# A two-layer decoder on one core: score rows made once and spread by DMA, inverses of 16x16 halves by columns on GpSimd, and full-height tails in the first experts' down product

## The chip, the cores and the metric

The kernel runs on one core of one Trainium2 chip. The metric is the device time of one launch in microseconds; it counts everything from the loads of the inputs to the last store. The names of the engines are those of the profile: PE (TensorE, matrix products and transposes), DVE (VectorE), ACT (ScalarE), POOL (GpSimd) and SP (the engine that here only issues DMAs and waits).

## The reference

Two decoder layers over 4 sequences of 256 tokens with 256 features. Each has an attention, a cross attention whose scores alone are returned or fed on, and a mixture of experts. Two parts matter here. The first experts, 16 of them, 4 per token, with a hidden size of 448, which is three times 128 and a rest of 64:

```python
logits = xf @ gate_inp.T
topv, topi = jax.lax.top_k(logits, K)                       # K = 4 of E = 16
w = jax.nn.softmax(topv, axis=-1)
u = jnp.einsum('nc,ehc->neh', xf, W_up)
g = jnp.einsum('nc,ehc->neh', xf, W_gate)
h = jax.nn.silu(g) * u
y = jnp.einsum('neh,ech,ne->nc', h, W_down, dense_w)
```

And the attention of the second layer, 16 heads of 16 features, which solves a triangular system per head:

```python
q, k = _rope(q, k)
s = jnp.einsum('bihd,bjhd->bhij', k, k) * scale             # strictly lower part
p = softmax of s over j < i                                 # row 0 is zero
A = p * beta[..., None] + eye(T)
u = solve_triangular(A, v, lower=True)
sc = jnp.einsum('bihd,bjhd->bhij', q, k) * scale            # causal
o = jnp.einsum('bhij,bhjd->bihd', softmax(sc), u)
return o @ Wo
```

## The kernel before

The program is a row of blocks; at the end of each, all engines meet in a barrier. Inside a block each engine runs its own instructions in the order in which they are written, and they wait for each other by semaphores. There is no scheduler: the loops of each engine's function are its order.

**experts0** (lines 760 to 1094). Tokens are sorted by expert into 47 blocks of 128 rows. Per block POOL gathers the rows (L839), PE transposes them and multiplies with the gate and up weights (L898), DVE and ACT make h, PE turns h into PSUM bank 5 (L910; its fourth piece has 64 rows), ACT copies it to `ht` in two instructions (L957, L958), and PE multiplies with the down weights in four pieces (L919). The fourth piece has 64 rows (`H0R`), the three others 128. Each of these float32 matmuls shows as two in the trace. ACT scales the result by the routing weight (L966) and POOL adds it into DRAM by an indirect DMA (L847). The weights of four experts lie in a ring; SP fetches the next when one is free.

**The projection block** of the second attention (L1187 to L1232). For each of 8 tiles of 128 tokens PE makes q, k, v and beta in PSUM (L93), with a ring of four pairs of banks; DVE multiplies with the rotation tables (L1225 to L1227), POOL adds the two products into `qk` (L1192), and ACT copies v and beta.

**The attention block** (from L1288). Iteration `it` works at three batches at once: scores, maxima and exponentials of batch `it` ("front"), inverse and solve of batch `it - 1` ("back"), attention and output of batch `it - 2` ("done"). An iteration has 16 pairs of heads `n`: eight of the k-k scores, then eight of the q-k scores. In a pair PE writes the scores of two heads (L1397, L1399, and the mask at L1404), DVE takes the row maxima (L1625), ACT exponentiates (L1555), PE transposes the result of the pair before (L1418), and ACT copies that out (L1571).

A score product is made exact by splitting q and k into a high and a low part. The left and right operands stand in 48 rows per head (high, high, low of the left against high, low, high of the right). These rows are the *slots*: ahead of each batch ACT writes high parts (L1540), POOL writes low parts (L1298), PE transposes the 48 pieces (L1382) and ACT copies them into `lt` (L1579). These 48 transposes stand ahead of the pairs of an iteration:

```python
for it in range(B + 2):
    for f in range(12):
        if front < B:
            turn_slots(front, f)
    for n in range(PAIRS1):
        ...
```

The solve works with 32x32 blocks on the diagonal, which are inverted first. POOL copies them out of the exponentials (L1310), they go through DRAM so that each block lies in one partition, and POOL scales them by the row factors (L1324, semaphore `scaled`). DVE then inverts 128 blocks at once: 15 *D* steps for the two 16x16 halves, 5 *W* and 4 *Y* steps for the block below them, each a multiply and a reduce (L1672, L1673). The order is a table: D in pairs 12 to 15 and at the start of the next iteration, W and the first two Y there too (`IN_TURNS`), the last two Y in pairs 0 and 1. The inverses go through DRAM (`dy`, L1362) into `xtri` (L1368), and the eight steps of the solve (`SOLVE`) stand in pairs 6 to 13: a product with the parts already solved, DVE's right side, a product with the inverse (L1464), and DVE's copy into `u`. The v rows are loaded by 16 DMAs (L1334) at the start of the block, and DVE waits for them ahead of its first maxima.

## Time and profile before

| what | us |
|---|---|
| median of 3 runs (lowest, highest) | 1130.79 (1128.73, 1132.91) |
| the profiled execution | 1129.13 |
| its span, first to last instruction | 1127.4 |
| PE busy in the span | 878.9 (78%) |
| DVE busy | 701.3 (62%) |
| ACT busy | 447.1 (40%) |
| POOL busy | 336.3 (30%) |

The shares are averages over stages with different limits, so the stages have to be looked at apart. In the trace the blocks of the first experts run from 191 to 477 us, the projection block from 510.8 to 533.2, the attention block from there to 883.5, and the cross attention and the second experts fill the rest. Times in the rows below are microseconds from the start of the span, and an engine is busy only while an instruction runs, not while it waits. The mean granted clock of PE over the span was 0.815 of its full speed.

### The profile page before, as it was taken

What the parts mean: (1) busy time and instruction counts of PE and PEld (TensorE: products, weight loads), DVE (VectorE), ACT (ScalarE), POOL (GpSimd) and SP (SyncE); (2) the same over time, 40 slices, a digit from 0 to 9 for tenths busy, and PEclk for the clock granted to TensorE, in tenths of its full rate; (3) what the DMA queues carried; (4) which work ended last, traced back from release to release, by engine and by line L of the source; (5) the groups of instructions that cost most, each with busy time, mean ns of one, the idle gap of its engine ahead of it and who ended that gap; (6) DMA issues with size and microseconds to landing.
All of it is one profiled execution on the core that took longest, in us unless ns stands there. A gap on an engine that the chain in (4) does not pass through costs nothing. (4 is left out here: it accounts for less than half of the span.)

```text
span 1127.4 us, 20346 instructions
## 1 busy us (share of the span) xinstructions
PE 878.9 (78%) x6850; PEld 593.3 (53%) x6863; DVE 701.3 (62%) x1719; ACT 447.1 (40%) x1265; POOL 336.3 (30%) x490
## 2 busy tenths in 40 slices
PE   8898523999999999907786988988955302799997
PEld 4698411566666666506564765765734202455554
DVE  3477786444344444144249577695786597788887
ACT  2443231333333333302776766766510111344544
POOL 0100101344444444344332313214100371244442
PEclk9999756999999999958656558669565756799999
DMA  4000450465455422220310301201201301133341
GB/s 141 6 1 1 132 196 18 108 176 142 113 127 128 113 44 44 34 82 2 36 40 1 58 23 39 41 2 39 42 26 15 103 0 43 56 126 126 126 126 51
DMA packets 104971, 76.76 MB, mean 68 GB/s; under 512 B 69014, under 2 KB 93846, under 8 KB 104630
## 3 DMA queue, kind: packets, MB, share of 16 engines
q1 hardware_dynamic: 95862, 62.94, 19.9%
q0 software_dynamic: 9024, 12.71, 6.5%
q8 instruction: 51, 0.84, 0.3%
q14 instruction: 34, 0.28, 0.1%
HBM read 59.56 MB, written 14.95 MB: 66 GB/s over the span
## 5 line engine op out<-in xcount | busy, mean ns | idle before, releaser
L898 PE MATMUL ps<-e_w,e_xgt 128*128 x376 | 163.4, 558 | 1.4 <-ACT e_xgt L948 1.4
L1555 ACT ACTIVATE a_e<-ps,a_nmax 128x128 f32<-128x128 f32 (+1 forms) x256 | 104.7, 423 | 76.0 <-DVE a_nmax L1625 75.5
L264 PE MATMUL ps<-ident,xn 128*128 128x128 f32 x96 | 23.1, 404 | 118.9 <-DVE xn L246 111.1
L1625 DVE TENSOR_REDUCE a_nmax<-ps 128x2 f32<-128x256 f32 (+1 forms) x128 | 65.3, 552 | 76.1 <-PE ps L1404 59.1
L1418 PE MATMUL ps<-ident,a_e 128*128 128x128 f32 x384 | 87.4, 392 | 29.9 <-ACT a_et L1571 19.8
L1051 DVE COPY e_id_back<-ps 128x2 f32<-128x2 f32 x47 | 7.5, 159 | 150.0 <-PE ps L877 150.0
L919 PE MATMUL ps<-e_w,e_ht 128*128 (+1 forms) x376 | 98.4, 392 | 0.8 <-ACT e_ht L958 0.8
L1857 POOL TENSOR_TENSOR e_wb<-e_staged,one 128x768 bf16<-128x768 f32 x48 | 72.1, 1504 | 88.6 <-PE ps L1950 88.6
L847 POOL DMA_INDIRECT e_total<-e_y,e_ids x47 | 75.5, 1607 | 70.8 <-ACT e_y L966 52.4
L839 POOL DMA_INDIRECT e_xg<-e_rows,e_ids x47 | 48.0, 1022 | 152.8 <-DVE e_ids L1054 122.5
L898 PEld LDWEIGHTS ps<-e_w,e_xgt 128*128 128x128 f32 x376 | 64.8, 192 | 53.4 <-issue 53.4
L1996 ACT ACTIVATE e_sg<-ps 128x512 bf16<-128x512 f32 x96 | 57.4, 598 | 76.7 <-PE ps L1966 65.5
L1418 PEld LDWEIGHTS ps<-ident,a_e 128*128 128x128 f32 x384 | 65.7, 203 | 37.5 <-ACT a_e L1555 35.8
L264 PEld LDWEIGHTS ps<-ident,xn 128*128 128x128 f32 x96 | 16.4, 202 | 125.5 <-DVE xn L246 122.4
L1310 POOL COPY a_dg<-a_e 32x64 f32<-32x64 f32 x256 | 53.7, 236 | 76.5 <-ACT a_e L1555 70.8
L2022 DVE TENSOR_TENSOR e_sw<-ps,e_sg 128x512 f32<-128x512 f32 x96 | 66.2, 690 | 15.1 <-ACT e_sg L1996 11.7
L919 PEld LDWEIGHTS ps<-e_w,e_ht 128*128 128x128 f32 (+1 forms) x376 | 63.8, 189 | 22.1 <-issue 17.0
L2028 DVE TENSOR_TENSOR e_h<-ps,e_sw 128x512 bf16<-128x512 f32 x96 | 66.3, 691 | 7.6
L1950 PE MATMUL ps<-e_wb,e_h 128*128 128x256 bf16 x392 | 58.7, 273 | 1.1 <-DVE e_h L2028 1.1
L1974 PE MATMUL ps<-e_xb,e_wb 128*128 128x512 bf16 x192 | 57.2, 380 | 1.8 <-DVE e_sw L2022 1.8
L1571 ACT ACTIVATE a_et<-ps 128x384 f32<-128x384 f32 x128 | 57.0, 508 | 3.3 <-PE ps L1418 2.7
L1043 DVE SCALAR_TENSOR_TENSOR e_hits<-e_lanes,e_place 128x1024 f16<-128x1024 f32 x47 | 57.1, 1216 | 0.2
(264 smaller groups left out, 1794.8 us busy)
## 6 DMA issues: line engine op xcount, KB each, us to landing
e_staged<-in_e_w SPq DMA_DIRECT2D x48, 384.0 KB, 3.0
e_w<-in_e_gate SPq DMA_DIRECT2D x16, 384.0 KB, 3.4
e_w<-in_e_up SPq DMA_DIRECT2D x16, 384.0 KB, 5.0
e_w<-in_e_down SPq DMA_DIRECT2D x16, 384.0 KB, 5.1
a_de<-a_dg SPq DMA_DIRECT2D x16, 128.0 KB, 3.2
a_blk<-a_de SPq DMA_DIRECT2D x4, 512.0 KB, 3.8
a_dy<-a_inv SPq DMA_DIRECT2D x4, 512.0 KB, 2.6
a_xtri<-a_dy SPq DMA_DIRECT2D x16, 128.0 KB, 3.7
```

The lines of the kernel that those rows point to most:

```text
L847: pool.indirect_dma_start(out=tables.total[:, :], out_offset=bass.IndirectOffsetOnAxis(ap=ids[:, b:b + 1], axis=0), in_=y[:, b % 2, :], in ...
L898: last = pe.matmul(k.ps[:, 2 * (b % 2) + m, 0:H0], xgt[:, b % 2, c, :], w[:, bass.ds(expert_of[b] % W0RING, 1), at:at + H0].rearrange("p a ...
L919: last = pe.matmul(k.ps[:, 4, 0:C], ht[0:n, b % 2, q, :], w[0:n, bass.ds(expert_of[b] % W0RING, 1), at:at + C].rearrange("p a n -> p (a n) ...
L1418: last = pe.transpose(k.ps[:, 4 + i, g * P:(g + 1) * P], e[:, at % 2, i, g * P:(g + 1) * P], k.ident[:])
L1555: last = act.activation(e[:, at % 2, i, cols], bank[:, cols], ACT.Exp, bias=nmax[:, kind, head + i, t:t + 1], accum_out=den[:, kind, b % 2 ...
L1625: dve.tensor_reduce(nmax[:, kind, head:head + 2, t], pair[:, :, cols], AX.X, ALU.max, negate=True)\
L1857: pool.tensor_tensor(self.w[:, j, :], self.staged[:, j, :], self.k.one[:].broadcast_to([P, WCOLS]), ALU.mult)\
L1950: last = pe.matmul(k.ps[:, 4 + t // 2, (t % 2) * C:(t % 2 + 1) * C], h[hj][:, t * P:(t + 1) * P], w[:, j, 2 * C:3 * C], start=False, stop= ...
L1974: last = pe.matmul(ring(2), w[:, j, C + c * P:C + (c + 1) * P], xb[:, c, tok], start=c == 0, stop=c == KC - 1)
L1996: act.activation(sg[:, half, :], k.ps[:, (3 * n) % 4, :], ACT.Silu).then_inc(silu_done, 1)
L2022: dve.tensor_tensor(sw[:, half, :], k.ps[:, (3 * n + 1) % 4, :], sg[:, half, :], ALU.mult)\
L2028: dve.tensor_tensor(h[j % 2][:, tok], k.ps[:, (3 * n + 2) % 4, :], sw[:, half, :], ALU.mult)\
```

## The change

In experts0 the fourth down matmul has 128 rows as the others. The rows that it adds are zeros: POOL clears that part of the weight ring once, ahead of the first fetch, and DVE clears PSUM bank 5 at the start of the block; ACT copies all of `ht` in one instruction.

In the second attention the slots are gone. POOL writes the rotated q and k of a tile in an order in which one transpose holds a feature and a pair of heads; PE transposes each tile in the projection block (`turn_tile`, with a ring of three pairs of banks for the projection), ACT copies the high parts, DVE subtracts for the low ones, and SP writes both to DRAM (`dqk`). From there `spread_slots` brings them into the 48-row form of `lt` by 18 DMAs per batch, for the first two batches in the projection block, for the third and fourth in the attention block. `lt` has two buffers. The transposes, copies and low parts ahead of each batch are removed. v is kept in another order, so that its DMAs move longer runs, and DVE waits for it at the first right side.

The D steps are replaced by `invert_diagonal` on POOL: one subtraction and 14 times a multiply and a subtract, column by column, after the scaling. W and Y stay on DVE and stand in pairs 0 to 5 of the next iteration; the solve stands in pairs 7 to 14.

```diff
+        sp.wait_ge(self.tail_set, 1)
...
+        pool.memset(self.w[:, :, 2 * KC * H0 + H0T * C:], 0.0).then_inc(self.tail_set, 1)
...
-                        n, at = P if q < H0T else H0R, 2 * KC * H0 + q * C
-                        last = pe.matmul(k.ps[:, 4, 0:C], ht[0:n, b % 2, q, :],
-                                         w[0:n, bass.ds(expert_of[b] % W0RING, 1), at:at + C].rearrange("p a n -> p (a n)"),
+                        at = 2 * KC * H0 + q * C
+                        last = pe.matmul(k.ps[:, 4, 0:C], ht[:, b % 2, q, :],
+                                         w[:, bass.ds(expert_of[b] % W0RING, 1), at:at + C].rearrange("p a n -> p (a n)"),
                                          start=q == 0, stop=q == H0T)
...
+                pe.wait_ge(tail_zeroed, 1)
...
                 def out_h(b):
                     act.wait_ge(h_turned, b + 1)
-                    act.activation(ht[:, b % 2, 0:H0T, :].rearrange("p q s -> p (q s)"), k.ps[:, 5, 0:H0T * SLOTS], ACT.Copy)
-                    act.activation(ht[0:H0R, b % 2, H0T, :], k.ps[0:H0R, 5, H0T * SLOTS:(H0T + 1) * SLOTS], ACT.Copy)\
+                    act.activation(ht[:, b % 2, :, :].rearrange("p q s -> p (q s)"), k.ps[:, 5, :], ACT.Copy)\
                        .then_inc(ht_out, 1)
...
+                dve.memset(k.ps[:, 5, :], 0.0).then_inc(tail_zeroed, 1)
...
+        def spread_slots(sp, b):
+            sp.wait_ge(qk_out, 16 * 2 * (b + 1))
+            for m in range(3):
+                for a, part in enumerate((0, 1, 0) if m == RK else (0, 0, 1)):
+                    for i in range(2):
+                        first = SLOT * i + HD * a
+                        sp.dma_start(lt[b % 2][first:first + HD, m, :, :].bitcast(F32), dqk[b, part, :, :, min(m, 1), i, :])\
+                          .then_inc(slots_in[b % 2], 16)
...
+                @block.sync
+                def _(sp):
+                    for b in range(B):
+                        sp.wait_ge(low_out, TPB * (b + 1))
+                        for part in range(2):
+                            sp.dma_start(dqk[b, part].rearrange("d g x i s -> (d g) (x i s)"),
+                                         turned[b][part][:].bitcast(F32).rearrange("p x i s -> p (x i s)")).then_inc(qk_out, 16)
+                        if b < 2:
+                            spread_slots(sp, b)
+                    sp.wait_ge(qk_out, 16 * 2 * B)
...
-                        pool.tensor_tensor(qk[:, t, :, :, :].rearrange("p a h d -> p (a h) d"), ra[:, t % 2, :, :],
-                                           rb[:, t % 2, :, :], ALU.add).then_inc(rotated, 1)
+                        if t >= 2:
+                            pool.wait_ge(qk_turned, t - 1)
+                        by_pair = lambda x: x[:, t % 2, :, :].rearrange("p (x g i) d -> p x g i d", x=2, i=2)
+                        pool.tensor_tensor(qk[:, t % 2, :, :, :, :].rearrange("p x i d g -> p x g i d"), by_pair(ra), by_pair(rb),
+                                           ALU.add).then_inc(rotated, 1)
...
+                                last = split_matmul(pe, k.ps[:, 2 * (t % 3) + bank, 0:n],
...
+                    def turn_tile(t):
+                        pe.wait_ge(rotated, t + 1)
+                        if t >= 2:
+                            pe.wait_ge(low_out, t - 1)
+                        for x in range(2):
+                            for i in range(2):
+                                last = pe.transpose(k.ps[:, 6 + t % 2, (2 * x + i) * P:(2 * x + i + 1) * P],
+                                                    qk[:, t % 2, x, i, :, :].rearrange("p d g -> p (d g)"), k.ident[:])
+                        last.then_inc(qk_turned, 1)
...
+                    for t in range(TILES):
+                        project_tile(t)
+                        if t >= 1:
+                            turn_tile(t - 1)
+                    turn_tile(TILES - 1)
...
+                    def high(t):
+                        act.wait_ge(qk_turned, t + 1)
+                        act.activation(turned[t // TPB][0][:, :, :, t % TPB * P:(t % TPB + 1) * P].rearrange("p x i s -> p (x i) s"),
+                                       k.ps[:, 6 + t % 2, :].rearrange("p (a s) -> p a s", a=4), ACT.Copy).then_inc(high_out, 1)
...
+                        if t >= 1:
+                            high(t - 1)
+                    high(TILES - 1)
...
+                    def low(t):
+                        part = lambda n: turned[t // TPB][n][:, :, :, t % TPB * P:(t % TPB + 1) * P].rearrange("p x i s -> p (x i) s")
+                        dve.wait_ge(high_out, t + 1)
+                        dve.tensor_tensor(part(1), k.ps[:, 6 + t % 2, :].rearrange("p (a s) -> p a s", a=4),
+                                          part(0).bitcast(F32), ALU.subtract).then_inc(low_out, 1)
...
+                        if t >= 1:
+                            low(t - 1)
+                    low(TILES - 1)
...
-        STEPS = [("D", r, r + 1) for r in range(1, HB)]
-        STEPS += [("W", 0, 3), ("W", 3, 6), ("W", 6, 9), ("W", 9, 13), ("W", 13, 16)]
+        STEPS = [("W", 0, 3), ("W", 3, 6), ("W", 6, 9), ("W", 9, 13), ("W", 13, 16)]
         STEPS += [("Y", 0, 6), ("Y", 6, 10), ("Y", 10, 13), ("Y", 13, 16)]
 
 
-        OWN = {12: STEPS[0:5], 13: STEPS[5:8], 14: STEPS[8:10], 15: STEPS[10:12]}
-        IN_TURNS = STEPS[12:22]
-        BEFORE = {0: STEPS[22:23], 1: STEPS[23:24]}
-        SOLVE = {6 + s: s for s in range(BLOCKS1)}
+        BEFORE = {0: STEPS[0:2], 1: STEPS[2:4], 2: STEPS[4:6], 3: STEPS[6:7], 4: STEPS[7:8], 5: STEPS[8:9]}
+        SOLVE = {7 + s: s for s in range(BLOCKS1)}
...
+        def invert_diagonal(engine, link, terms, j):
+
+            if j == 0:
+                return engine.tensor_tensor(inv_d[:, :, :, 0:HB], eye[:].rearrange("p (o c) r -> p o c r", o=1).broadcast_to([P, 2, HB, HB]),
+                                            l_d[:, :, :, 0:HB].rearrange("p g r c -> p g c r"), ALU.subtract)
+            n = HB - 1 - j
+            terms = terms[:, 0:2 * j * n].rearrange("p (g c i) -> p g c i", g=2, c=j)
+            below = inv_d[:, :, 0:j, j + 1:HB]
+            link(engine.tensor_tensor(terms, inv_d[:, :, 0:j, j:j + 1].broadcast_to([P, 2, j, n]),
+                                      l_d[:, :, j + 1:HB, j:j + 1].rearrange("p g i o -> p g o i").broadcast_to([P, 2, j, n]), ALU.mult))
+            return engine.tensor_tensor(below, below, terms, ALU.subtract)
 
...
+                    pool.wait_ge(scaled, b + 1)
+                    if b >= 1:
+                        pool.wait_ge(dy_out, 16 * b)
+                    for j in range(HB - 1):
+                        last = invert_diagonal(pool, link, d_prod, j)
+                        if j < HB - 2:
+                            link(last)
+                        else:
+                            last.then_inc(d_done, 1)
+                    pool.wait_ge(d_done, b + 1)
...
                     for g in range(4):
-                        sp.dma_start(vq[BLOCK * g:BLOCK * (g + 1), q, :, :, :], v[BLOCK * q:BLOCK * (q + 1), :, g:HN:4, :]).then_inc(v_in, 16)
...
+                    if b + 2 < B:
+                        sp.wait_ge(scored, PAIRS1 * (b + 1))
+                        spread_slots(sp, b + 2)
...
-                def turn_slots(b, f):
...
-                    pe.wait_ge(slot_done, 3 * (TPB * b + t) + type_ + 1)
-                    for g in range(4):
-                        last = pe.transpose(k.ps[:, 4 + f % 2, g * P:(g + 1) * P],
-                                            slots[:, type_, :, :].rearrange("p h s -> p (h s)")
-                                            [:, (4 * part + g) * P:(4 * part + g + 1) * P], k.ident[:])
...
-                    left = lt[LK if kind == KK else LQ]
+                        pe.wait_ge(slots_in[b % 2], 16 * 18 * (b // 2 + 1))
...
-                    if 0 <= back < B:
-                        invert(back, IN_TURNS)
...
+                        if (kind, a) == ("W", 0):
+                            dve.wait_ge(d_done, b + 1)
...
+                        if b == 0:
+                            dve.wait_ge(v_in, 16 * 16)
...
-                        if front < B and n in OWN:
-                            invert(front, OWN[n])
```

The next rows are SP's order around the end of the projection block before (`a_vq` are the rows of v, `a_de` the diagonal blocks):

```order
L1160 DMA a_wo<-in_a_wo 128x2x256
L315 UNCONDITIONAL_BRANCH
L1330 UNCONDITIONAL_BRANCH [waits barrier_Pool_Activation_PE_DVE_SP_release]
L1334 DMA a_vq<-a_et 32x32x16 x16
L1339 DMA a_de<-a_dg 32x32x32 [waits a1_diag_out]
L1339 DMA a_de<-a_dg 32x32x32 x3
```

And after, from the second batch's writes on (the first batch's four rows ahead are the same); `a_dqk` is the copy in DRAM and `a_lt` the operands of the scores:

```order
L1216 DMA a_dqk<-a_qk 128x1024 [waits a1_low_out]
L1216 DMA a_dqk<-a_qk 128x1024
L1126 DMA a_lt<-a_dqk 16x8x256 [waits a1_qk_out]
L1126 DMA a_lt<-a_dqk 16x8x256 x17
L1216 DMA a_dqk<-a_qk 128x1024 [waits a1_low_out]
L1216 DMA a_dqk<-a_qk 128x1024
L1216 DMA a_dqk<-a_qk 128x1024 [waits a1_low_out]
L1216 DMA a_dqk<-a_qk 128x1024
L1210 UNCONDITIONAL_BRANCH [waits a1_qk_out]
L1408 UNCONDITIONAL_BRANCH [waits barrier_Pool_Activation_PE_DVE_SP_release]
L1412 DMA a_vq<-a_et 32x8x64 x16
```

SP, which issued nothing in that block, now issues 8 writes and 36 reads there, and it waits for the last writes ahead of the barrier.

POOL's order behind the scaling of a batch's blocks, before:

```order
L1324 TENSOR_TENSOR a_blk<-a_blk,a_s_blk 128x1024 [waits a1_s_in,a1_blk_in]
L1298 TENSOR_TENSOR a_slots<-a_qk,a_slots 128x16x16 [waits a1_slot_high] x6
L1310 COPY a_dg<-a_e 32x2x32 [waits a1_de_out,a1_exped]
L1310 COPY a_dg<-a_e 32x2x32 x7
L1310 COPY a_dg<-a_e 32x2x32 [waits a1_exped]
```

And after, with the 28 steps cut to the first three and the last (`a_inv` holds the inverses, `a_d_prod` the products of one column):

```order
L1395 TENSOR_TENSOR a_blk<-a_blk,a_s_blk 128x1024 [waits a1_s_in,a1_blk_in]
L1361 TENSOR_TENSOR a_inv<-a_eye,a_blk 128x2x16x16 [waits a1_scaled]
L1366 TENSOR_TENSOR a_d_prod<-a_inv,a_blk 128x28 [waits a1_d_step]
L1368 TENSOR_TENSOR a_inv<-a_inv,a_d_prod 128x2x14 [waits a1_d_step]
L1366 TENSOR_TENSOR a_d_prod<-a_inv,a_blk 128x52 [waits a1_d_step]
...
L1368 TENSOR_TENSOR a_inv<-a_inv,a_d_prod 128x2x14 [waits a1_d_step]
L1386 COPY a_dg<-a_e 32x2x32 [waits a1_de_out,a1_exped,a1_d_done]
L1386 COPY a_dg<-a_e 32x2x32 x7
```

The six low parts are gone; the subtraction and 28 chained steps stand between the scaling and the next batch's diagonal copies.

DVE's order at the last Y steps of a batch, before (`a_nmax` are the maxima of one pair of heads):

```order
L1672 TENSOR_TENSOR a_prod<-a_prod,a_inv 128x640 [waits a1_step]
L1673 TENSOR_REDUCE a_inv<-a_prod 128x16x4 [waits a1_step]
L1625 TENSOR_REDUCE a_nmax<-ps 128x2 [waits a1_scored,a1_step]
L1625 TENSOR_REDUCE a_nmax<-ps 128x2
L1672 TENSOR_TENSOR a_prod<-a_prod,a_inv 128x624
L1673 TENSOR_REDUCE a_inv<-a_prod 128x16x3 [waits a1_step]
L1625 TENSOR_REDUCE a_nmax<-ps 128x2 [waits a1_scored,a1_step]
L1625 TENSOR_REDUCE a_nmax<-ps 128x2
L1672 TENSOR_TENSOR a_prod<-a_prod,a_inv 128x768
L1673 TENSOR_REDUCE a_inv<-a_prod 128x16x3 [waits a1_step]
L1625 TENSOR_REDUCE a_nmax<-ps 128x2 [waits a1_scored]
L1625 TENSOR_REDUCE a_nmax<-ps 128x2
```

And after, from the first W step of a batch:

```order
L1692 TENSOR_TENSOR a_prod<-a_inv,a_blk 128x768 [waits a1_d_done]
L1693 TENSOR_REDUCE a_prod<-a_prod 128x48 [waits a1_step]
L1692 TENSOR_TENSOR a_prod<-a_inv,a_blk 128x624 [waits a1_step]
L1693 TENSOR_REDUCE a_prod<-a_prod 128x48 [waits a1_step]
L1655 TENSOR_REDUCE a_nmax<-ps 128x2 [waits a1_scored,a1_step]
L1655 TENSOR_REDUCE a_nmax<-ps 128x2
L1692 TENSOR_TENSOR a_prod<-a_inv,a_blk 128x480
L1693 TENSOR_REDUCE a_prod<-a_prod 128x48 [waits a1_step]
L1692 TENSOR_TENSOR a_prod<-a_inv,a_blk 128x448 [waits a1_step]
L1693 TENSOR_REDUCE a_prod<-a_prod 128x64 [waits a1_step]
L1655 TENSOR_REDUCE a_nmax<-ps 128x2 [waits a1_scored,a1_step]
```

Before, only the last two Y steps stood between maxima and the other steps ahead of all of them; now every W and Y step follows the maxima of a pair, and the first W waits for POOL's `d_done`.

## Rows read from the trace of the kernel before

**Rows 1.** Stretches: length, PE, PEld, DVE, ACT, POOL busy, PEclk, DMA share, GB/s.
```profile
191.00:477.00 286.00, 284.37 (x1383) 170.63 (x1384) 114.93 (x327) 92.71 (x234) 118.43 (x91) 0.99 0.45 101
601.00:611.60 10.60, 8.26 (x50) 6.40 (x52) 10.08 (x16) 8.35 (x16) 3.39 (x3) 0.83 0.00 1
673.20:684.80 11.60, 9.60 (x53) 7.10 (x51) 11.05 (x17) 8.91 (x17) 2.75 (x3) 0.72 0.01 1
```

**Rows 2.** Timeline, PE, experts0: start, us, line, matmuls, count.
```profile
301.88 1.67 PE L898 MATMUL ps<-e_w,e_xgt 128*128 x4
303.38 0.34 PE L877 MATMUL ps<-e_tokens,e_hits 128*128 128x2 f16 x8
...
303.84 2.09 PE L919 MATMUL ps<-e_w,e_ht 128*128 x8
305.86 1.77 PE L898 MATMUL ps<-e_w,e_xgt 128*128 x4
307.47 0.60 PE L910 MATMUL ps<-ident,e_h 128*128 128x128 f32 x4
...
309.87 2.09 PE L919 MATMUL ps<-e_w,e_ht 128*128 x8
```

**Rows 3.** Timeline, PE, 304.4 to 305.0: the full-height part alone.
```profile
304.06 1.24 PE L919 MATMUL ps<-e_w,e_ht 128*128 x5
```

**Rows 4.** PE by line and shape: busy us, mean ns, idle.
```profile
L919 PE MATMUL ps<-e_w,e_ht 128*128 x282 | 68.9, 381 | 0.8 <-ACT e_ht L958 0.8
```

**Rows 5.** Timeline, POOL, experts0: the scatter of a block, [idle before].
```profile
306.72 1.59 POOL L847 DMA_INDIRECT e_total<-e_y,e_ids  x1 [1.09 <-ACT e_y L966]
```

**Rows 6.** Timeline: second projected tile, and the first scores.
```profile
517.67 0.69 DVE L1225 TENSOR_TENSOR a_ra<-ps,a_tables 128x512 f32<-128x512 f32 x1 [1.18 <-PE ps L93]
519.10 1.29 POOL L1192 TENSOR_TENSOR a_qk<-a_ra,a_rb 128x512 f32<-128x512 f32 x1 [1.25 <-DVE a_rb L1227]
...
546.12 0.33 PE L1397 MATMUL ps<-a_lt 48*128 48x128 f32 x2 [0.69 <-ACT a_lt L1579]
```

**Rows 7.** Timeline, SP, attention1: DMA issues of the first batch.
```profile
583.39 10.07 SPq L1357 DMA_DIRECT2D a_share<-a_s_by_quarter  x16
620.27 0.34 SPq L1362 DMA_DIRECT2D a_dy<-a_inv  x1
622.91 3.37 SPq L1368 DMA_DIRECT2D a_xtri<-a_dy  x4
```

**Rows 8.** DMA issues by line: size, median us to landing.
```profile
a_xtri<-a_dy SPq DMA_DIRECT2D x16, 128.0 KB, 3.7
```

**Rows 9.** Timeline, PE, first hand-over between batches.
```profile
599.41 1.51 PE L1418 MATMUL ps<-ident,a_e 128*128 128x128 f32 x6 [1.99 <-ACT a_et L1571]
...
611.47 0.33 PE L1397 MATMUL ps<-a_lt 48*128 48x128 f32 x2 [0.78 <-ACT a_lt L1579]
```

**Rows 10.** Stretches, tile a_prod alone: DVE busy (count), PEclk, DMA, GB/s.
```profile
586.60:602.50 15.90, 10.92 (x30) 0.50 0.02 2
602.50:620.30 17.80, 15.27 (x18) 0.79 0.00 1
```

**Rows 11.** POOL by line and shape: busy us, mean ns, idle.
```profile
L656 POOL TENSOR_TENSOR e_gate_s<-e_gate_w,e_gate_s 128x32 fp32r<-128x32 f32 x1 | 0.3, 252 | 0.1
L380 POOL TENSOR_TENSOR x<-x,a_fcb 128x256 f32<-128x256 f32 x8 | 5.6, 737 | 40.6 <-DMA a_fcb<-in_a_fcb 40.6
```

**Rows 12.** Timeline, DVE and POOL, attention1: inverses.
```profile
586.68 0.67 DVE L1672 TENSOR_TENSOR a_prod<-a_inv,a_blk 128x2 f32<-128x2 f32 x1 [1.65 <-POOL a_blk L1324]
622.90 1.02 DVE L1625 TENSOR_REDUCE a_nmax<-ps 128x2 f32<-128x256 f32 x2 [1.73 <-PE ps L1404]
805.88 1.91 POOL L1324 TENSOR_TENSOR a_blk<-a_blk,a_s_blk 128x1024 f32<-128x1024 f32 x1 [14.83 <-DMA a_s_blk<-a_ds]
807.83 0.16 DVE L1672 TENSOR_TENSOR a_prod<-a_inv,a_blk 128x2 f32<-128x2 f32 x1
839.93 0.95 DVE L1673 TENSOR_REDUCE a_inv<-a_prod 128x48 f32<-128x768 f32 x1
```

More of the change, by code:

```diff
@@ L738, in prepare @@
         pool.wait_ge(const_set, 11)
-        pool.memset(self.steps[:, 0:1], -1.0).then_inc(const_set, 1)
         pool.affine_select(out=self.before[:], in_=self.before[:], compare_op=ALU.is_gt, fill=0.0, base=0,
@@ L1140, in attention1 @@
         inv = inv_pad[:, 0:BLOCK, :]
+        eye = tmp("eye", [P, BLOCK // 2, BLOCK // 2], F32)
         with ExitStack() as first:
@@ L1149, in attention1 @@
             bb = ft("bb", [P, HN], F32)
+            qk = ft("qk", [P, 2, 2, 2, HD, HN // 2], F32)
+            turned = [[ft(f"qk{b}{part}", [P, 2, 2, S], F32R) for part in range(2)] for b in range(B)]
             ra = ft("ra", [P, 2, 2 * HN, HD], F32)
@@ L1231, in _ @@
                                       ALU.add)
-        slots = tmp("slots", [P, 3, HN, SLOT], F32)
-        lt = [tmp(f"lt{m}", [P, GROUPS, S], F32R) for m in range(3)]
         nmax = tmp("nmax", [P, 2, HN, TPB], F32)
@@ L1396, in scores @@
                         bank = k.ps[:, 2 * (at % 2) + i, :]
[L1397 removed]
+                        pe.matmul(bank[:, 0:P], left[rows, g, 0:P], right[rows, g, 0:P], start=True, stop=False,
                                   skip_group_check=True)
[L1399 removed]
+                        pe.matmul(bank[:, P:E1COLS], left[rows, g, P:S], right[rows, g, 0:S], start=False, stop=False,
                                   skip_group_check=True)
@@ L1602, in _ @@
                             out_e(front, n - 1)
-                        if n == 11 and front + 1 < B:
-                            for type_ in range(3):
-                                slots_high(front + 1, 0, type_)
                         if n == 10:
```

125 lines of the change are left out of this document (36 added, 89 removed).

## The prediction

> **What bounds the kernel now.** I read the busy line and the slices of the page first, then the busy time by stretches, then timelines, then durations by line and shape. Two stretches bear on the change. In the first experts stage PE is busy 284.4 of 286.0 us at a granted clock of 0.99, which is the upper of its levels (2.4 GHz), while DVE is busy 115, ACT 93 and POOL 118 us [rows 1]: what PE saves there the span saves, until another chain is as long. A block of 128 rows takes PE 6.03 us, the distance from one group of down matmuls to the next (303.84 to 309.87) [rows 2]. In the attention (the four batches end at 884 us) no engine is full. The work runs in pairs of heads: scores on PE, maxima on DVE, exponentials on ACT, transposes on PE. Between batches the pipeline runs dry: the last transposes of a batch start at 599.41 and take 1.51, the first scores of the next start at 611.47 [rows 9], and in two such stretches, of 10.6 and 11.6 us, DVE is busy nearly throughout (10.1 and 11.1) beside PE's slot transposes; there is a third like them [rows 1].
>
> **Full tails.** The eight down matmuls hold PE from 303.84 to 305.86, 2.02 us [rows 2]. Five of full height show 1.24 us, of which one alone takes 0.38, so they follow each other every 0.215 us [rows 3, 4]; eight would take 1.72. So the two matmuls of 64 rows and the return to full height cost 0.30. The four gate and up matmuls behind them take 1.61 (305.86 to 307.47), the four elsewhere in the block 1.50 (301.88 to 303.38) [rows 2]: 0.10 more, of which I count all. 0.40 x 47 blocks = 18.8 us. The matmuls get no shorter by having 64 rows, and none longer by having 128, as the row of full ones says. DVE's new memset of 128x512 in PSUM is no dearer than the 128x512 product on PSUM of 0.69 [rows 6]; it stands ahead of the routing, and I charge 0.6. The weights' memset on POOL and the merged copy on ACT (93 of 286 us busy [rows 1]) lie beside other work. PE is full, so what is late next is POOL's scatter, which waits for ACT's y and takes 1.59 [rows 5]; POOL's 118 busy us leave it 2.4 a block at 5.6. **Full tails: -18.2**, bounds 0 and -20.
>
> **A later start of the attention.** First scores before: 546.12 [rows 6]. Now the score rows go by DRAM. The second tile is rotated at 519.10 + 1.29 = 520.4 [rows 6]; behind it PE finishes the third tile's projection, then makes four transposes (0.25 each, from six in 1.51 [rows 9]), ACT copies, DVE subtracts (0.69 for that size [rows 6]) behind its next rotation: about 523.8. Two 512 KB writes, with 2.64 us from issue to the dependent issue as for dy [rows 7], and the second's issue: 527.5. Eighteen issues follow on SP. No row shows this shape; the nearest are the shares, 16 in 10.07 (0.63), dy at 0.34 and xtri at 0.84 [rows 7]; I take 0.63: 11.3 us, 538.8. The second batch: two more writes and their landing behind queued packets, 4 us, 18 issues, 554. Then four writes and their landing, 5.5 us, which SP awaits ahead of the barrier that all engines wait for: 560. First scores 560.1: **+14**. At 0.34 it is +4 (packets then limit), at 0.84 +22.
>
> **Hand-overs.** The transposes of slots, their copies, ACT's high and POOL's low parts go, and so does DVE's wait there; the scores of the next batch follow the last transposes directly (599.41 + 1.51 = 600.9, before 611.47: 10.6 [rows 9]). Over three hand-overs this is three times the mean of the two stretches, 33.3 us [rows 1]: **-33**. What is late next is the e chain of the last pair, which remains in both. Bounds: -36 and -20, the latter if DVE or POOL holds the first pair of the batch. The spreads of batches 2 and 3 (18 issues, 11 us on SP) stand ahead of SP's wait for the inverse, which comes later.
>
> **Inverses.** On DVE the D steps were 30 instructions, 10.92 us busy [rows 10], mostly in the last four pairs of a batch. Ahead of the first, DVE waits 1.65 us for the scaled blocks [rows 12], with the next pair's maxima queued behind; that wait goes in the first batch, and with it some 1.1 of D that the pairs' idle time doesn't cover (my estimate, from 1.73 idle a pair): **-2.8**, bounds 0 and -8; in later batches nothing, since the solve paces the pairs. The W and Y steps, 15.27 us in 18 [rows 10], move from the dry stretch into pairs 0 to 5, 2.5 us each. A plain pair leaves DVE 1.73 us idle beside 1.02 of maxima [rows 12], every second one more: I charge 0.3 a pair over 18 pairs, **+5.4** (bounds 0 and 9).
>
> Then the last Y ends at pair 5 (before: pair 1) and the first solve stands at pair 7 (before: 6). From the end of the inverse dy takes 2.64, three xtri issues 2.5 [rows 7], and the last lands after at most 3.7 [rows 8]: about 8 us, and the wait is in PE's order, with the scores of later pairs queued behind it. Pairs at 3 us give it some 4 of cover: **+11** for three batches (bounds 0 and 18).
>
> POOL's D is one instruction of 512 elements and 28 of 28 to 112, each waiting for the one before. TENSOR_TENSORs of 128x32 took 252 ns, of 128x256 737 [rows 11]: 0.183 us and 2.16 ns an element. The 28 have 2,240 elements (2 x 2 x the sum of j(15 - j) for j from 1 to 14): 4.8 + 5.1 + 28 links of some 0.08 (a chained one shows 0.1 idle [rows 11]) + 1.3 for the first = 13.5. I take 14, bounds 10.9 (DVE's own [rows 10]) and 24 (every one at 737). It begins when the blocks are scaled, which ends right ahead of 586.68 in the first batch [rows 12]; DVE needs it after the maxima of the next batch's first pair, by these terms at 600.9 - 2.8 + 2.2 = 600.3: just in time, and with some 4 us in hand in the two batches after, whose last pairs are longer. So it costs nothing there. The next batch's diagonal copies stand behind it on POOL, and ACT's third exponentials wait for these; still covered at 14. In the last batch nothing covers it: before, from 805.88 + 1.91 = 807.8 to 840.9 (839.93 + 0.95) [rows 12] is 33.1; now 14 + the W and Y of 15.3 with their gaps, 16.4, = 30.4: **-2.6**.
>
> One rule speaks against this part. DVE's 128x2 product took 0.67 us at 586.68 while POOL worked, and 0.16 at 807.83 with POOL idle [rows 12]. The Trainium skill ("GPSIMD Engine Reference", section 8, Key points) says that GpSimd shares its SBUF interfaces with VectorE, with contention against DVE instructions with two SBUF inputs; these rows agree. Here DVE mostly reads PSUM while D runs, so the sum keeps 14. The same page (section 7, Performance pitfalls for Q7 kernels) states some 2.9 instead of 1.9 cycles an element for reads whose step is over 8 bytes; the multiplies read columns at a 128-byte stride, and by it D would be an estimated 1.8 us longer, which no row here shows.
>
> **The sum.** -18.2 + 14 - 33 - 2.8 + 5.4 + 11 - 2.6 = -26.2 on the profiled execution of 1129.1 us (2 of them outside its span): 1102.9. That execution lies 1.7 below the median of the runs; I forecast 1103.
>
> **Rivals.**
> - POOL's chain becomes the bound (slower). If each small step is held up beside DVE as DVE's own was, by 0.5 us [rows 12], D takes 28: 14 more in the first batch and the last, about 10 in the two between, +48: 1150. With 24 it is +36, 1138. Four delays less 8 of slack use up the gain of 26.2 from a D of about 22.6 us on. For it: the contention of the two rows. Against: DVE's inputs are in PSUM for the maxima, and the slow row is DVE's own. The rule on the shared interfaces, cited above from the Trainium skill ("GPSIMD Engine Reference", section 8), is this mechanism.
> - The start and the stalls are dearer: issues at 0.84 (+8) and 2 us more per first solve (+6): 1116. For it: xtri too reads DRAM into part of the partitions, and is the dearest. Against: its runs are shorter (32 elements).
> - Full tails gain little, because POOL's loop takes PE's place: it waits 1.09 for ACT, scatters 1.59 and awaits the landing of the scatter before [rows 5]. If that loop is at 5.9 us, 6 of 18 are left: 1115. Or the 0.40 is not the height at all, and the change doesn't do what it says there: 1121.
> - Start and stalls are cheap (issues at 0.34, first solves covered): -10 and -8: 1085.
>
> **How the numbers follow.** Forecast, 1095 to 1110: 0.48. Dearer start and stalls: 0.16. Small gain of the tails: 0.13 (0.04 of it none at all). Cheap start: 0.15. POOL as the bound: 0.08. The range of 1086 to 1121 leaves out the POOL case and the ends of the others. 0.5%, which a measurement here can tell from no change, is 5.7 us: under 1125.1 lie all but the POOL case and a joint failure of tails and start: faster 0.86, same 0.07, slower 0.07.
>
> **What would show it.** The down matmuls every 5.6 us with no gap behind the fourth; the 18 spread issues in 11 us and first scores at 542 (560 less 18 saved); hand-overs of 6 to 7 us from the last scores to the next; D in 13 to 16 us on POOL, ahead of the second pair; PE waiting 3 to 5 us for xtri in pair 7. I am wrong if D lasts over 20 us, if the 5.6 stays at 6.0, or if first scores come much later than 550.

## The result: 1117.9 us, 1.2% faster, with half of the forecast gain

The changed kernel took 1117.94 us (median of 4 runs, 1116.98 to 1122.13) against 1131.67 for the kernel before, measured beside it: a ratio of 0.9876 (95% interval 0.9857 to 0.9896). The forecast of 1103 had the sign and the range (1086 to 1121), but 28 us of gain became 14. The profiled execution took 1117.96, its span 1116.2; granted clock 0.795, before 0.815.

The table divides both spans at the same places of the program. The predicted column is the prediction's terms put into these stages. The stages add up to -11.2, not -13.7, because the profiled execution of the kernel before lies 2.5 below its median.

| stage | predicted | before | after | change |
|---|---|---|---|---|
| start to the first expert product | +0.6 | 191.1 | 193.8 | +2.7 |
| expert blocks | -18.8 | 284.2 | 267.8 | -16.4 |
| to the projection's first product | 0 | 35.5 | 36.8 | +1.3 |
| from there to the first scores | +14 | 35.3 | 60.2 | **+24.9** |
| iteration 0, to the next batch's first scores | -13.4 | 65.4 | 51.2 | -14.1 |
| iterations 1 and 2 | -11.4 | 148.4 | 136.5 | -11.8 |
| iteration 3 and the rest of the block | +2.9 | 123.7 | 125.7 | +2.0 |
| what follows | 0 | 243.9 | 244.2 | +0.3 |

The forecast missed by 15 us, of which 10.9 lie in one row. Every other row lies within 2.4 of its term.

### The profile page after: what moved, and what is told of

Same layout as the page of the kernel before. It is cut to its first block and busy times, and to the rows that moved or that the text cites. A ratio compares the mean times of both kernels' runs of the same rounds, so it can differ in the third digit from the quotient of the medians.

```text
span 1116.2 us, 19960 instructions
## 1 busy us (share of the span) xinstructions
PE 839.5 (75%) x6703; PEld 582.6 (52%) x6703; DVE 667.9 (60%) x1608; ACT 410.2 (37%) x1154; POOL 370.5 (33%) x583
## 5 line engine op out<-in xcount | busy, mean ns | idle before, releaser
L899 PE MATMUL ps<-e_w,e_xgt 128*128 x376 | 158.7, 545 | 1.4 <-ACT e_xgt L950 1.4
L1655 DVE TENSOR_REDUCE a_nmax<-ps 128x2 f32<-128x256 f32 (+1 forms) x128 | 65.4, 552 | 92.7 <-PE ps L1471 92.2
L920 PE MATMUL ps<-e_w,e_ht 128*128 x376 | 89.5, 381 | 1.3 <-ACT e_ht L959 0.8
L899 PEld LDWEIGHTS ps<-e_w,e_xgt 128*128 128x128 f32 x376 | 68.5, 192 | 40.8 <-issue 38.5
L1386 POOL COPY a_dg<-a_e 32x64 f32<-32x64 f32 x256 | 58.2, 254 | 67.5 <-ACT a_e L1606 45.7
L920 PEld LDWEIGHTS ps<-e_w,e_ht 128*128 128x128 f32 x376 | 67.8, 190 | 10.4 <-issue 3.1
L1724 DVE COPY a_u<-ps 32x64 f32<-32x64 f32 (+1 forms) x160 | 33.1, 207 | 47.0 <-PE ps L1529 45.0
```

The source lines that it names most:

```text
L899: last = pe.matmul(k.ps[:, 2 * (b % 2) + m, 0:H0], xgt[:, b % 2, c, :], w[:, bass.ds(expert_of[b] % W0RING, 1), at:at + H0].rearrange("p a ...
L920: last = pe.matmul(k.ps[:, 4, 0:C], ht[:, b % 2, q, :], w[:, bass.ds(expert_of[b] % W0RING, 1), at:at + C].rearrange("p a n -> p (a n)"), ...
L1655: dve.tensor_reduce(nmax[:, kind, head:head + 2, t], pair[:, :, cols], AX.X, ALU.max, negate=True)\
```

## The profile after

PE's timeline in the first experts (start, length, line, matmuls, count, [idle before]) answers to [rows 2]:

```profile
300.56 1.89 PE L920 MATMUL ps<-e_w,e_ht 128*128 x8
302.29 1.67 PE L899 MATMUL ps<-e_w,e_xgt 128*128 x4
...
306.19 1.89 PE L920 MATMUL ps<-e_w,e_ht 128*128 x8
...
311.82 1.89 PE L920 MATMUL ps<-e_w,e_ht 128*128 x8
...
317.86 0.91 PE L920 MATMUL ps<-e_w,e_ht 128*128 x3 [0.24 <-issue]
```

The eight down matmuls hold PE for 1.73 us (300.56 to 302.29) instead of 2.02; a block takes 5.63 us (306.19 to 311.82), the forecast 6.03 less 0.40. The last row is the exception: PE waits 0.24 for its own issue, and that block takes 6.04. Five times, at every eighth block, such a longer block (5.81 to 6.04) and one of 5.73 behind it come; together they cost 1.9 of the missing 2.4 us. In two of the five the trace shows a wait of PE, 0.24 and 0.15; what causes the pairs is open.

SP's timeline (DMA issues: start, time from the first issue to the end of the last, count), from the projection block to the first batch's solve:

```profile
509.81 0.82 SPq L1216 DMA_DIRECT2D a_dqk<-a_qk  x2
513.78 12.98 SPq L1126 DMA_DIRECT2D a_lt<-a_dqk  x18
526.80 1.06 SPq L1216 DMA_DIRECT2D a_dqk<-a_qk  x2
534.91 11.45 SPq L1126 DMA_DIRECT2D a_lt<-a_dqk  x18
546.41 2.49 SPq L1216 DMA_DIRECT2D a_dqk<-a_qk  x4
558.40 1.95 SPq L1412 DMA_DIRECT2D a_vq<-a_et  x3
...
633.35 0.34 SPq L1443 DMA_DIRECT2D a_dy<-a_inv  x1
636.01 2.39 SPq L1449 DMA_DIRECT2D a_xtri<-a_dy  x4
```

The issues cost about what was assumed (11.3 us): 18 in 12.98 and 11.45. The waits did not. From the second writes' issue to the reads behind them are 8.1 us (526.80 to 534.91), forecast 4; from the last four writes to the barrier 12.0 (546.41 to 558.40), forecast 5.5. The DMA table (operation, count, size, median us from issue to landing) says the same:

```profile
a_lt<-a_dqk SPq DMA_DIRECT2D x72, 128.0 KB, 6.0
a_dqk<-a_qk SPq DMA_DIRECT2D x8, 512.0 KB, 7.7
```

The eight writes apart (the view of line L1216):

```profile
DMA to landing us min/median/max: 2.7/7.7/9.6
```

The 2.64 that the prediction took from `dy`, which moves 512 KB too, held for the first of these writes, ahead of which no spread was queued: it landed after 2.7. The six behind a spread took 6.9 to 9.6 with the same size, so it is the queue and not the write that costs. What the queues were doing stands in the stretches (columns as in [rows 1]), of after and then of before:

```profile
518.00:530.00 12.00, 4.98 (x32) 3.92 (x30) 5.14 (x11) 2.71 (x7) 3.39 (x3) 0.81 1.12 148
538.00:550.00 12.00, 0.00 (x0) 0.00 (x0) 0.00 (x0) 0.00 (x0) 0.00 (x0) 0.50 1.11 148
552.00:556.00 4.00, 0.00 (x0) 0.00 (x0) 0.00 (x0) 0.00 (x0) 0.00 (x0) 0.50 1.00 389
```

```profile
485.00:487.00 2.00, 0.00 (x0) 0.00 (x0) 0.00 (x0) 0.00 (x0) 0.00 (x0) 0.50 1.07 379
```

While the rows are spread, the DMA engines are full (shares 1.12 and 1.11) and move 148 GB/s, in the first spread beside busy engines and in the second beside idle ones. In the kernel before a full queue that read DRAM into 128 partitions (`x`, in packets of 1 KB as the spread's) moved 379, and the writes here, from 128 partitions, move 389. A batch's spread is 18 x 128 KB = 2.36 MB: 16 us at 148 GB/s, so it outlasts its 11 to 13 us of issues, and the writes queue behind it.

PE around the start, the first hand-over and the first solve:

```profile
558.59 0.48 PE L1464 MATMUL ps<-a_lt 48*128 48x128 f32 x2 [33.47 <-PEq L1210]
...
603.68 0.48 PE L1464 MATMUL ps<-a_lt 48*128 48x128 f32 x2
...
609.80 0.48 PE L1464 MATMUL ps<-a_lt 48*128 48x128 f32 x2
...
636.53 1.51 PE L1483 MATMUL ps<-ident,a_e 128*128 128x128 f32 x6 [0.56 <-ACT a_et L1622]
641.48 0.62 PE L1529 MATMUL ps<-a_vq,a_xtri 32*32 32x16 f32 x32 [3.43 <-issue]
```

PE stands still for 33.47 us before the first scores. The hand-over from the last scores to the next takes 6.1 us (603.68 to 609.80), forecast 6 to 7, and the wait for `xtri` 3.43, forecast 3 to 5. From `dy` on SP (633.35) to the solve's first product (641.48) are 8.1 us, as forecast.

POOL's inversion of the first batch (timeline):

```profile
598.79 1.53 POOL L1361 TENSOR_TENSOR a_inv<-a_eye,a_blk 128x512 f32<-128x512 f32 x1
600.40 0.25 POOL L1366 TENSOR_TENSOR a_d_prod<-a_inv,a_blk 128x28 f32<-128x28 f32 x1
...
606.55 0.45 POOL L1366 TENSOR_TENSOR a_d_prod<-a_inv,a_blk 128x112 f32<-128x112 f32 x1
607.08 0.40 POOL L1368 TENSOR_TENSOR a_inv<-a_inv,a_d_prod 128x112 f32<-128x112 f32 x1
...
612.48 0.26 POOL L1368 TENSOR_TENSOR a_inv<-a_inv,a_d_prod 128x28 f32<-128x28 f32 x1
```

From 598.79 to 612.74: 14.0 us, the value taken. DVE meets its end with a short wait (its timeline):

```profile
612.77 0.96 DVE L1692 TENSOR_TENSOR a_prod<-a_inv,a_blk 128x768 f32<-128x768 f32 x1 [0.57 <-POOL a_inv L1368]
```

## The experiments

My theory: the tails are worth what was forecast, the attention's interior too, and the start is lost to the spread's packets, not to SP's issues. Rivals: the tails or POOL's chain gave too little; SP's issues or the packets' form (1 KB runs) are the price. Each ratio is to the kernel before as measured beside that run. Differences between two changed kernels are of medians taken at different times, among which the kernel before varied by 1.8 us, so they are good to about 2 us.

**The tails apart.** `e1_tails` is the kernel before with the tails' edits alone; `e2_no_tails` is after with the same edits undone.

```diff
-                        last = pe.matmul(k.ps[:, 4, 0:C], ht[0:n, b % 2, q, :],
+                        last = pe.matmul(k.ps[:, 4, 0:C], ht[:, b % 2, q, :],
```

> The kernel before with the full-height tails alone. What it tells apart: how much of the 13.7 us that the whole change gained belongs to the tails. My theory, from the trace after (a block every 5.63 us instead of 6.03, with some blocks of 5.7 to 6.0 among them): 15 us faster than before, so 1116 to 1118, about as fast as the whole change. Rival A, that the blocks are bound by POOL's scatters: at most 8 us faster, 1123. Rival B, that the attention part brought the gain: no change, 1131.

> The changed kernel with the tails of 64 rows as before, so the attention part alone. My theory, from the traces: the later start (+25) and the shorter attention (-24) cancel, 1131 to 1134, the same as before. Rival B: 10 us or more faster than before, 1121 or less. Rival C, that the tails' gain and the attention's are not additive: a time that differs from before + after - tails alone by over 4 us.

Measured: 1116.02 (0.9861, 0.9834 to 0.9888) and 1136.97 (1.0035, 1.0021 to 1.0049). The tails save 17.2 alone and 19.0 beside the rest (18.0 by the ratios), so within the 2 us they add. The whole attention part by itself makes the kernel 0.35% slower, some 3 us above the time expected for it.

**The second spread off the path.** `e3_late_spread` issues it at the start of the attention block, where 51 us of pairs cover it.

```diff
-                        if b < 2:
-                            spread_slots(sp, b)
+                        if b == 0:
+                            spread_slots(sp, 0)
...
             def _(sp):
+                spread_slots(sp, 1)
                 for q in range(P // BLOCK):
```

> The changed kernel with the second batch's 18 spread DMAs moved out of the projection block to the start of SP's attention program, so that only the first batch's spread and the eight writes stand ahead of the barrier. My theory, that the barrier waits for the DMA packets of the two spreads and the writes behind them: first scores at about 537 instead of 558.6, 20 to 22 us less, 1096 to 1098. Rival D, that SP's queue merely moves: the second spread then delays the v rows and the diagonal blocks, and half or more comes back as waits of DVE or PE for v or the blocks in the first two iterations, 1106 to 1112. Rival E, that the first spread alone sets the start: 1112 or more.

Measured: 1101.45 (0.9718, 0.9694 to 0.9741). SP's and PE's timelines:

```profile
514.15 11.83 SPq L1126 DMA_DIRECT2D a_lt<-a_dqk  x18
526.02 4.18 SPq L1216 DMA_DIRECT2D a_dqk<-a_qk  x6
540.83 11.46 SPq L1126 DMA_DIRECT2D a_lt<-a_dqk  x18
```

```profile
541.02 0.48 PE L1465 MATMUL ps<-a_lt 48*128 48x128 f32 x2 [15.57 <-PEq L1210]
```

The scores begin 17.6 us earlier, and the kernel is 16.5 faster than after: within the 2 us, what the start loses is lost from the total one for one. The time lies between the theory (1096 to 1098) and rival D (1106 to 1112): the scores came at 541, not 537, because the six writes still waited behind the first spread (526.02 to 540.83). This run does not tell issues from packets, since both moved.

**What limits the packets.** `e5_contiguous` stores q and k in DRAM so that the spread reads 8 KB runs (and the writes go in 1 KB runs):

```diff
-        dqk = nc.dram_tensor("a1_dqk", (B, 2, HD, HN // 2, 2, 2, S), F32, kind="Internal").ap()
+        dqk = nc.dram_tensor("a1_dqk", (B, 2, 2, 2, HD, HN // 2, S), F32, kind="Internal").ap()
```

> The changed kernel with the copy in DRAM laid out so that each spread DMA reads 8 KB in one run per partition instead of eight runs of 1 KB 4 KB apart, and the writes make runs of 1 KB instead of 4 KB. Number of DMAs and bytes unchanged. My theory, that the reads are bound by the rate of 1 KB packets (144 KB per us, 112 ns each, in the trace after): a spread takes 11 us or less (bound by SP's issues) instead of 16, the writes 2 to 3 us longer each, first scores some 8 us earlier, 1108 to 1112. Rival F, that SP's issues are the bound: a spread takes as long as before, the writes longer, 1118 to 1124.

`e4_merged` has 12 DMAs a batch, six of which bring one source into 32 partitions by a broadcast:

```diff
+                        if n == 2:
+                            source = source.rearrange("(a d) g s -> a d g s", a=1).broadcast_to([2, HD, HN // 2, S])
```

> The changed kernel with the rows of an operand in another order (low of the right against high of the left first), so that two of its three parts are equal neighbours and one DMA writes both: 12 DMAs a batch, six of them into 32 partitions, instead of 18 into 16. Bytes, packets and their size unchanged. It tells apart what holds a spread at 16 us and 144 KB per us. Theory G, that a DMA into 16 partitions reaches too few ways into SBUF, whatever the packet: those into 32 run faster, a spread takes 11 to 13 us, first scores 6 to 10 us earlier, 1108 to 1112. Theory H, that the reads from DRAM set the rate: 16 us as before, 1117 to 1119. Theory D, that SP's issues set it: 12 of 0.65 instead of 18, 8 to 9 us a spread, 1102 to 1106.

`e9_wide` is e3 with four copies in DRAM (low, high, high, low), so that a batch is 6 DMAs into 48 partitions:

```diff
+            for m in (LK, RK, LQ):
+                for i in range(2):
+                    at = 0 if m == RK else 1
+                    sp.dma_start(lt[b % 2][SLOT * i:SLOT * i + 3 * HD, m, :, :].bitcast(F32),
+                                 dqk[b, at:at + 3, :, :, min(m, 1), i, :].rearrange("a d g s -> (a d) g s"))\
```

> The late spread, and the copy in DRAM kept in four parts (low, high, high, low), so that the three parts of an operand are one stretch and one DMA fills 48 partitions: 6 DMAs a batch of 384 KB instead of 18 of 128 KB into 16 partitions. Bytes and packets of the spread unchanged, the writes are twice as many (8 MB in all instead of 4). It tells apart what holds the spread's rate at 144 KB per us, which the merged kernel could not (its six broadcast DMAs ran on two engines). Theory G, the few partitions: a spread's 2.36 MB move at 220 KB per us or more, in 8 to 11 us. Theory H, the reads from DRAM or the 1 KB packet itself: 16 us, 144 KB per us as before. In time the doubled writes ahead of the barrier, some 8 us, take back what the spread gains: by G 1098 to 1104, by H 1106 to 1112.

Measured: e5 1122.29 (0.991, 0.9885 to 0.9934), e4 1183.19 (1.0445, 1.0405 to 1.0485), e9 1109.37 (0.9783, 0.975 to 0.9817). SP's timeline in e5:

```profile
514.40 8.69 SPq L1126 DMA_DIRECT2D a_lt<-a_dqk  x18
523.14 0.97 SPq L1216 DMA_DIRECT2D a_dqk<-a_qk  x2
537.24 8.20 SPq L1126 DMA_DIRECT2D a_lt<-a_dqk  x18
```

Stretches within the spread, e5, e4, e9, the last with one within its writes:

```profile
518.00:530.00 12.00, 5.08 (x32) 4.04 (x30) 5.29 (x11) 2.69 (x7) 3.50 (x3) 0.82 1.02 135
```

```profile
517.00:523.00 6.00, 5.63 (x34) 4.66 (x33) 4.09 (x9) 2.21 (x7) 3.00 (x3) 1.00 0.13 46
```

```profile
520.00:530.00 10.00, 2.11 (x15) 1.41 (x13) 3.09 (x7) 1.65 (x4) 2.22 (x2) 0.73 1.12 175
532.00:544.00 12.00, 0.00 (x0) 0.00 (x0) 0.00 (x0) 0.00 (x0) 0.00 (x0) 0.50 1.03 420
```

Long runs give 135 GB/s with full engines, so the size of a run is not the limit. Nor are SP's issues: in e5 the 18 take 8.69 instead of 12.98 us, and yet the second spread begins 2.3 us later (537.24, after 534.91). So e5's time lies where rival F put it, but not for F's reason. In e4 the share is 0.13 of 16 engines, the time of about two of them: its spreads last 30 us with the broadcasts, so this run says nothing of the question and failed by its own construction. With 48 partitions and a third of the DMAs the rate is 175, more than 148 and less than the 220 that theory G asked for, so e9 bears out neither G nor H, though its time lies in H's range. It is slower than e3 all the same: it writes twice as much, and the barrier waits for it (first scores 547.9).

The rates order themselves by how many partitions a DMA fills (16: 148, 48: 175, 128: 379). The Trainium skill ("SBUF — State Buffer", section "Door 1: The DMA port swizzle") says that the rate depends on the SBUF ports that a transfer's partitions reach, with 104 GB/s measured for the first 16 partitions, 196 for 64 and 328 for 128. The trace agrees in the order, and its 16 partitions are above the page's figure (here DMAs into several ranges of 16 are queued together); by 104 a spread would be an estimated 22.7 us, which would have spoken for a dearer start. e9 changed the partitions and the size of a DMA together, so the runs do not show that ports alone are the cause.

**The inverses.** `e7_rows_dve` takes D back to VectorE by rows, in the pairs it had, with the rest of after kept; `e8_columns_dve` lets VectorE do POOL's own 29 instructions in those pairs.

```diff
-                        last = invert_diagonal(pool, link, d_prod, j)
...
+                        if front < B and n in OWN:
+                            invert_front(front, OWN[n])
```

> The changed kernel with the D steps undone: 15 multiplies and reduces by rows on DVE, 12 of them in pairs 12 to 15 as in the kernel before, three ahead of the first W. My sum priced the move of D to POOL at -2.8 in the first batch and -2.6 in the last, and at nothing between: 1122 to 1125. Rival J, that POOL's chain of 14 us holds up DVE's first W and the next batch's diagonal copies in every batch: 1112 or less. Rival K, that D in DVE's pairs costs its 10.9 us in every batch: 1140 or more.

> The changed kernel with the same 29 column steps on DVE, in pairs 12 to 15, instead of on POOL. It tells the engine from the arithmetic: the elements are few (28 to 112), and on DVE such a step took 0.16 to 0.29 in the trace before, so D is 7 to 8 us there instead of 14 on POOL. My theory, that POOL's D is covered but for the last batch: about the same in the first three, where DVE's pairs become longer by about 2 each, 4 to 5 us less in the last; 1115 to 1121. Rival L, that DVE's wait for the scaled blocks in pair 12, with maxima queued behind it, costs as before: 1122 or more.

Measured: 1141.99 (1.0079, 1.0056 to 1.0101) and 1131.91 (0.9997, 0.998 to 1.0014). DVE in e7 and in e8:

```profile
600.03 0.16 DVE L1694 TENSOR_TENSOR a_prod<-a_inv,a_blk 128x2 f32<-128x2 f32 x1 [2.16 <-POOL a_blk L1395]
...
618.44 0.62 DVE L1696 TENSOR_REDUCE a_inv<-a_prod 128x30 f32<-128x450 f32 x1
```

```profile
599.24 1.07 DVE L1362 TENSOR_TENSOR a_inv<-a_eye,a_blk 128x512 f32<-128x512 f32 x1 [1.80 <-POOL a_blk L1395]
...
611.57 0.21 DVE L1369 TENSOR_TENSOR a_inv<-a_inv,a_d_prod 128x28 f32<-128x28 f32 x1
```

D's move to POOL is worth 24.0 us against rows on VectorE and 14.0 against columns there (21.9 and 13.6 between the profiled spans). Both expectations missed, and the times lie with rivals K and L. The prediction gave the move 5.4 (2.8 and 2.6). From first scores to first scores, e7's first three iterations are 2.1, 3.5 and 4.5 us longer than after's, and the last with the rest of the block is 10.3 longer. With D left on DVE, the rest of the change would thus have gained some 3.6 in the attention block, where the prediction's terms without D add up to -16.6. The terms don't add; only their sum was right. One reading is that the dry stretch between batches had made room for D and is gone. That is not shown, and it can't be all of it: the largest part comes in the last iteration, which no hand-over follows. There the blocks are scaled 4.8 us later behind the batch's first scores, and the inverse takes another 5.2 longer from there.

**The solve one pair later** (`e6_solve8`, for the first three batches).

```diff
-        SOLVE = {7 + s: s for s in range(BLOCKS1)}
+        SOLVES = [{8 + s: s for s in range(BLOCKS1)}] * B + [{7 + s: s for s in range(BLOCKS1)}] * 2
```

> The changed kernel with the solve of the first three batches in pairs 8 to 15 instead of 7 to 14 (its last copy then stands ahead of the next iteration's first maxima); the last batch is unchanged. It tests the price of PE's wait for xtri, which the trace after shows as 4.0 to 4.5 us in pair 7 of each of three iterations. My theory, that the wait is pure loss: it goes, 9 to 13 us less, 1105 to 1109. Rival I, that the pairs behind the wait only catch up, or that the hand-over grows by the solve's last step: 0 to 4 us less, 1114 to 1118.

Measured: 1108.39 (0.9804, 0.9755 to 0.9852), as expected, 9.6 below after (8.2 by the ratios). PE:

```profile
642.61 0.44 PE L1529 MATMUL ps<-a_vq,a_xtri 32*32 32x16 f32 x32 [1.07 <-issue]
```

The wait shrinks from 3.43 to 1.07, and in the two iterations behind from 3.04 and 3.54 to 0.61 and 0.40 (the expectation put the waits of after at 4.0 to 4.5, which the trace does not show). These 7.9 us are most of the gain, so the `xtri` term was a real stall of PE's order, which another pair of scores covers.

**A version that beats both.** `x_best` puts these together: the wide spread with the key rows first, the other batches' writes no longer awaited ahead of the barrier (their tiles lie in a buffer first used in iteration 1), the second spread in the attention block, the solve in pairs 8 to 15.

```diff
-            sp.wait_ge(qk_out, 16 * 2 * (b + 1))
+            sp.wait_ge(qk_out[b], 16 * 4)
...
-                    sp.wait_ge(qk_out, 16 * 2 * B)
...
+                    if n == HN // 2:
+                        pe.wait_ge(slots_q[b % 2], 16 * 2 * (b // 2 + 1))
```

> What the experiments point to: the wide spread of the first batch with the key rows first (the scores of the first eight pairs wait for these alone), the writes of the other batches no longer awaited ahead of the barrier (their tiles lie in a buffer that is free until the second batch), the second spread after it, and the solve in pairs 8 to 15. If the start is bound by what stands ahead of the barrier: first scores at 524 to 532 instead of 558, and PE's wait for xtri gone: 1072 to 1085. If the other batches' writes and spreads then collide with v and the diagonal blocks in the first iteration: 1086 to 1095.

Measured: 1089.08 (0.9609, 0.9585 to 0.9634), in the range of the second case, with first scores at 534.5 instead of 524 to 532. DVE waits for D, and SP's timeline shows why:

```profile
594.30 0.96 DVE L1703 TENSOR_TENSOR a_prod<-a_inv,a_blk 128x768 f32<-128x768 f32 x1 [7.24 <-POOL a_inv L1372]
```

```profile
548.97 17.72 SPq L1417 DMA_DIRECT2D a_vq<-a_et  x16
566.74 3.35 SPq L1422 DMA_DIRECT2D a_de<-a_dg  x4
```

SP's 16 v DMAs, held back behind the second spread, delayed the first batch's diagonal blocks and so D. `x_best2` issues v behind the first batch's shares:

```diff
+                    if b == 0:
+                        for q in range(P // BLOCK):
+                            for g in range(4):
+                                sp.dma_start(vq[BLOCK * g:BLOCK * (g + 1), q, :, :, :], v[BLOCK * q:BLOCK * (q + 1), :, g, :, :]).then_inc(v_in, 16)
```

> The best kernel so far with the 16 DMAs for v moved from the start of SP's attention program to behind the first batch's shares. In the run before this one SP issued them until 566.7 us, so that the diagonal blocks of the first batch left 6.8 us later than their copies were ready, POOL's D ended at 594.3, and DVE stood 7.2 us in the second pair of the second batch waiting for it. My theory, that POOL's 14 us of D have no cover beyond the hand-over, so each microsecond by which the scaling is late is paid: the wait goes, 5 to 7 us less, 1082 to 1085. Rival, that the v rows then come too late for the first right side or collide with the second spread: 1088 or more.

Measured: 1084.35 (0.9567, 0.9549 to 0.9585), as expected. The wait is 0.72, and the scores begin at 533.62:

```profile
587.03 0.96 DVE L1704 TENSOR_TENSOR a_prod<-a_inv,a_blk 128x768 f32<-128x768 f32 x1 [0.72 <-POOL a_inv L1372]
```

## Why the prediction was half right

- **Full tails** (-18.2): 17.2 alone, 19.0 beside the rest. Right, and the rival in which POOL's loop holds the blocks at 5.9 us is out: the period is 5.63. (At 5.6 a block POOL's 118 busy us leave it 3.1, not the 2.4 written.)
- **A later start of the attention** (+14, bounds +4 and +22): +24.9, and first scores at 558.6, past the 550 that was named as a sign of being wrong. This step failed, in size and not in kind: the waits for writes behind the spread's packets were put far too low. Its 0.63 an issue nearly held (0.72 and 0.64), and set against the start of the projection the first spread ends 0.4 us from where it was put (526.80 + 12.44 = 539.2, forecast 538.8; the 12.44 is the earlier start of the projection, 510.84 less 498.40). Behind it, "two more writes and their landing behind queued packets, 4 us" took 8.1, and "four writes and their landing, 5.5 us" took 12.0: 10.6 of the 10.9 us by which the stage missed. What stood in their place were 16 us of spread packets at 148 GB/s, behind which the writes land after 6.9 to 9.6 us. The packets were counted as a limit at the cheap end alone, and their rate was nowhere worked out. A row of before would have shown what to divide by, but only for 128 partitions: 2.36 MB at 379 GB/s are 6.2 us, which hides behind the issues; at 148 they are 16.
- **Hand-overs, W and Y in pairs, D, `xtri`** (-13.4, -11.4, +2.9 by stages): -14.1, -11.8, +2.0. The sum was right, and not its parts: e7 gives D's move 24 where 5.4 stood, and the rest that much less, so the agreement is in good part luck. Terms that change the same engine's order must be worked out together.
- **POOL's D** (14 us): 14.0. The rival of POOL as the bound is out (by its own rule, four delays less 8, a D of 24 would have cost 32 and not the 36 written); its steps of 0.24 to 0.46 us show no delay of 0.5 beside DVE. The Trainium skill's rule of dearer strided reads ("GPSIMD Engine Reference", section 7) finds little here: a multiply of 112 elements, which reads a column, took 0.45, the subtract of as many, which does not, 0.40.
- **The rival of a dearer start** (1116) has the measured time by another road: it wanted 0.84 an issue and 2 us more per first solve, and neither happened.
- Not explained: +2.7 ahead of the first expert product, and +1.3 between the experts and the projection. DVE's memset took 0.49. The first expert product comes at 192.7 in e1, which has the memset, and at 192.7 in e2, which has not, and at 193.1 to 195.3 in the other runs, so these runs tie the 2.7 to no part of the change.

## What to carry to other kernels

When work moves from engines to DMAs, divide its bytes by a rate measured for the same number of partitions, compare that with the time of the issues, and add what is queued to every landing that someone awaits. Ask what a term is worth in the kernel that the other terms leave behind: here D's move, priced at 5 us against the order before and worth 14 to 24 in the order after. Data of later batches should not stand ahead of a barrier: moving one spread behind it took 17.6 of the start's 24.9 us back, and 16.5 of the kernel's time.

## What the runs showed of the hardware that was not expected

- Rate of full DMA queues by partitions filled or read: 16: 148 GB/s (135 with 8 KB runs); 48: 175; 128: 379 read, 389 to 420 written.
- A 512 KB write landed 2.7 us after its issue through empty queues and 6.9 to 9.6 us after it behind a spread of 2.36 MB.
- While reads with a broadcast outer dimension of 2 ran, the DMA share was 0.13 of 16 engines, the time of about two, at 46 GB/s.
- With full tails every eighth block of the experts takes 5.81 to 6.04 us instead of 5.63, and the next 5.73. In two of five a wait of 0.24 (the row at 317.86) and 0.15 shows, with no semaphore named behind it.
- The subtraction of 512 elements took 1.53 us on POOL and 1.07 on DVE; the largest column multiplies 0.45 to 0.46 and 0.35.
